# ScalarE copies the weights of ten tiles of an expert layer, and the routing of 384 tokens is cut into smaller pieces

### What does this kernel compute?

```python
logits = xf @ router_w.T
probs = jax.nn.softmax(logits, axis=-1)
topk_probs, topk_idx = jax.lax.top_k(probs, TOP_K)          # TOP_K = 2
topk_probs = topk_probs / jnp.sum(topk_probs, axis=-1, keepdims=True)
combine = jnp.zeros((N, E), dtype=x.dtype).at[jnp.arange(N)[:, None], topk_idx].add(topk_probs)
h = gelu_new(jnp.einsum('nc,ech->neh', xf, w_fc) + b_fc)    # E = 8, C = 128, H = 512
out = jnp.einsum('neh,ehc->nec', h, w_proj) + b_proj
y = jnp.einsum('nec,ne->nc', out, combine)
```

### What does the change do?

The routing of the near tokens on VectorE, until now done after tiles 2, 4, 5 and 8, is cut into pieces after tiles 2, 3, 5, 6, 7, 8 and 10; TensorE counts after tile 5 instead of tile 4. The copies of the first weights of tiles 4 to 13 go from VectorE to ScalarE, behind the activation of the tile two before. VectorE waits for the last of them before its loop.

```diff
--- before.py
+++ after.py
@@ -106,6 +106,8 @@
 REST_BEHIND = 5
 
 PRO = {0: 12, 1: RING}
+
+ACT_COPIES = range(RING, PRO[0] + 2)
 NBOUND = 3 * NE
 
 NEAR_AT = 6
@@ -981,11 +983,28 @@
                         act.wait_ge(sem("o_ready"), t - (RING - 1) + tiles_before(l))
                     act.activation(hg[:, c % RING, :], hb[:, c % 2, :], fn).then_inc(sem("hg_ready"), 1)
 
+                if l == 0:
+                    regs = [act.alloc_register(f"a_expert_{c}") for c in range(RING)]
+
+                def lay_out(t, e):
+
+                    act.wait_ge(sem("w_ready"), RING)
+                    act.wait_ge(sem("h_ready"), t - (RING - 1))
+                    act.copy(w_ring[t % RING], w_in[:, bass.ds(e, 1), :].rearrange("p e h -> p (e h)")).then_inc(sem("w_ready"), 1)
+
                 modulate(0, 0)
                 modulate(0, 1)
                 for t in range(PRO[l]):
                     modulate(0, t + 2)
                     nonlinear(0, t)
+                    if l == 0 and t + 2 in ACT_COPIES:
+                        if t + 2 == ACT_COPIES[0]:
+                            act.wait_ge(sem("slots_far"), 1)
+                        if (t + 2) % RING == 0:
+                            n = min(RING, ACT_COPIES[-1] - t - 1)
+                            act.reg_load(regs[0:n], eid[0:1, bass.ds(t + 2, n)])
+                            e = [act.snap(r, min_val=0, max_val=NE - 1) for r in regs[0:n]]
+                        lay_out(t + 2, e[(t + 2) % RING])
                     if l == 0 and t == 1:
                         router_near()
                 rounds = (T - 2) // RING
@@ -1437,7 +1456,7 @@
                             near_turned()
                         if t == 2:
                             near_logits()
-                        if t == 4:
+                        if t == 5:
                             count("near")
                 if l == 0:
 
@@ -1838,7 +1857,7 @@
                 v.wait_ge(sem("hT_used"), QUADS[g] + -(-n // 4))
                 signal(v.tensor_copy(lg[:, lo:hi, :], pl), "lg_read", NTH[g])
 
-            def choose(g):
+            def choose_first(g):
                 lo, hi, experts = GROUPS[g]
                 n = hi - lo
                 s = slice(lo, hi)
@@ -1847,6 +1866,10 @@
                     v.wait_ge(sem("tables_set"), 7 + len(GROUPS))
                 lowest(lg[:, s, :], top[:, 0, s], first[0][:, s, :], lo, hi)
                 then(v.scalar_tensor_tensor(out=lg2[:, s, :], in0=first[0][:, s, :], scalar=-3e38, in1=lg[:, s, :], op0=ALU.mult, op1=ALU.add))
+
+            def choose_second(g):
+                lo, hi, experts = GROUPS[g]
+                s = slice(lo, hi)
                 lowest(lg2[:, s, :], top[:, 1, s], first[1][:, s, :], lo, hi)
                 signal(v.tensor_tensor(chosen[:, s, :], first[0][:, s, :], first[1][:, s, :], ALU.add), "chosen", NTH[g])
 
@@ -1897,13 +1920,17 @@
                 then(v.tensor_tensor(jump[:], partial[:], base[:], ALU.subtract))
                 then(v.tensor_tensor(jump[:], jump[:], thr[:], ALU.subtract))
 
-            def plan_near():
+            def size_near():
 
                 n, inc, tot, cmp_t = row_sizes("near")
                 then(v.tensor_scalar(thr[:], left[:], -1.0, float(P), ALU.mult, ALU.add))
                 then(v.tensor_tensor(base[:], inc[:, :, n - 1], thr[:], ALU.subtract))
                 then(v.tensor_tensor(cmp_t, per_tile(base[:], n), step128[:, 0:n].unsqueeze(1).to_broadcast([P, NE, n]), ALU.is_gt))
                 v.tensor_tensor(inc, inc, tot, ALU.subtract)
+
+            def plan_near():
+
+                cmp_t = cmp_f[:, 0:NE * NA].rearrange("p (e j) -> p e j", e=NE)
                 then(v.tensor_reduce(ntile[:], cmp_t, AX.X, ALU.add))
                 running(bound[:, 2 * NE:3 * NE], ntile[:], bound[:, 2 * NE - 1:2 * NE])
                 then(v.tensor_tensor(jump[:], bound[:, 2 * NE:3 * NE], ntile[:], ALU.subtract))
@@ -1912,7 +1939,7 @@
                 then(v.scalar_tensor_tensor(out=jump[:], in0=jump[:], scalar=float(P), in1=base[:], op0=ALU.mult, op1=ALU.subtract))
                 then(v.tensor_tensor(jump[:], jump[:], thr[:], ALU.subtract))
 
-            def place(g):
+            def place_rows(g):
 
                 lo, hi, experts = GROUPS[g]
                 n = hi - lo
@@ -1925,6 +1952,11 @@
                 then(v.tensor_tensor(c, c, by_row(jump), ALU.mult))
                 then(v.tensor_tensor(q, q, by_row(base), ALU.add))
                 then(v.tensor_tensor(q, q, c, ALU.add))
+
+            def place(g):
+
+                lo, hi, experts = GROUPS[g]
+                s = slice(lo, hi)
                 for k in range(experts):
                     then(v.tensor_tensor(cand[:, s, :], pose[:, s, :], first[k][:, s, :], ALU.mult))
                     then(v.tensor_reduce(posf[:, s], cand[:, s, :], AX.X, ALU.add))
@@ -2077,7 +2109,8 @@
                     layernorm(x, xn, NA, NT, "rows_far")
                     return next_queries(0)
                 if it == 1:
-                    choose("far")
+                    choose_first("far")
+                    choose_second("far")
 
                     def change(f, dst):
                         base, a, b = f(W0) - W0, f(_up(W0)) - _up(W0), f(_down(W0)) - _down(W0)
@@ -2087,6 +2120,7 @@
                     change(_down, tsc[:, 7:8])
                     read_counts("far")
                     plan_far()
+                    place_rows("far")
                     place("far")
                     then(tile_experts(0, TFULL, NE))
 
@@ -2199,7 +2233,8 @@
                     if not last or t + 2 < T:
                         if c % RING == 2:
                             fetch(k, c + 2)
-                        lay_out(k, c + 2)
+                        if l == 1 or not isinstance(t, int) or t + 2 not in ACT_COPIES:
+                            lay_out(k, c + 2)
                     if not last or t < T:
                         bias_up(k, c)
                     if not isinstance(t, int) or t >= 2:
@@ -2210,14 +2245,23 @@
                     if l == 0:
                         if t == 2:
                             read_logits("near")
-                            choose("near")
-                        if t == 4:
+                            choose_first("near")
+                        if t == 3:
+                            choose_second("near")
+                        if t == 5:
                             read_counts("near")
+                            size_near()
+                        if t == 6:
                             plan_near()
-                        if t == 5:
+                        if t == 7:
+                            place_rows("near")
+                        if t == 8:
                             place("near")
-                        if t == 8:
+                        if t == 10:
                             signal(tile_experts(TFULL, T + 1, NBOUND), "near_experts", 1)
+                if l == 0:
+
+                    v.wait_ge(sem("w_ready"), ACT_COPIES[-1] + 1)
                 first = PRO[l] % (2 * RING)
                 lo = PRO[l] // (2 * RING)
                 hi = (T - 2 - first) // (2 * RING)
```

### Where does the old version spend its time?

One profiled execution on the slowest core, in us unless ns is written; L12 is line 12 of the kernel. 1 busy time (PEld: TensorE's weight loads), 2 busy tenths in 40 slices (PEclk: granted clock), 3 DMA queues, 4 the chain that ended last, 5 costly groups with the idle time before them and its releaser, 6 DMA issues.

```text
span 394.2 us, 7916 instructions
## 1 busy us (share of the span) xinstructions
PE 291.2 (74%) x2211; PEld 221.1 (56%) x2212; DVE 289.8 (74%) x855; ACT 174.4 (44%) x356; POOL 184.5 (47%) x317
## 2 busy tenths in 40 slices
PE   1692888767952778969679999979967903999950
PEld 1482326523231231459679999967456802999940
DVE  7678999999578999278866676625798594688840
ACT  1213593215830228965334555544536620555510
POOL 8574486580057660002377445545135762245550
PEclk9877568555795556989999999989997555899995
DMA  3299999993011112011123222167900223233310
GB/s 88 29 342 331 336 375 373 377 375 106 2 35 48 41 54 30 2 28 40 42 76 64 78 70 65 32 175 235 284 2 3 95 79 91 56 94 100 86 40 0
DMA packets 45442, 47.09 MB, mean 119 GB/s; under 512 B 11614, under 2 KB 29619, under 8 KB 45409
## 3 DMA queue, kind: packets, MB, share of 16 engines
q1 hardware_dynamic: 41424, 39.21, 32.8%
q0 software_dynamic: 3936, 7.49, 6.1%
q10 hardware_dynamic: 48, 0.00, 0.0%
HBM read 19.50 MB, written 28.09 MB: 121 GB/s over the span
## 4 chain that ended last, share of the span: by engine, by line
PE 41%; DVE 33%; issue 7%; ACT 5%; POOL 4%; DMA 4%; SPq 2%; DVEq 0%; POOLq 0%; ACTq 0%
PE ps L1407 12%; PE ps L1418 11%; DVE mx L2030 10%; PE ps L1235 3%; ACT wide L884 2%; PE ps L1218 2%; POOL rows L654 2%; DMA rows<-token_rows,posu 2%; SPq L317 2%; PE ps L1257 2%; PE ps L1391 1%; DVE ps L2291 1%; DMA xs<-rows 1%; DMA small<-in_L_attn_lnd_w 1%; PE ps L1472 1%
## 5 line engine op out<-in xcount | busy, mean ns | idle before, releaser
L666 POOL DMA_INDIRECT back<-ys,places x39 | 38.7, 991 | 68.8 <-DVE ys L2176 63.2
L654 POOL DMA_INDIRECT rows<-token_rows,posu x48 | 47.9, 997 | 42.8 <-DVE posu L1931 22.4
L1418 PE MATMUL ps<-w_out,hg 128*128 x496 | 66.1, 278 | 0.3 <-DVE ys L2176 0.3
L1418 PEld LDWEIGHTS ps<-w_out,hg 128*128 128x128 f32 x496 | 60.9, 194 | 0.6 <-issue 0.4
L982 ACT ACTIVATE hg<-hb 128x512 f32<-128x512 f32 x62 | 39.1, 630 | 39.3 <-DVE hb L2165 33.4
L2165 DVE TENSOR_TENSOR hb<-ps,b_in 128x512 f32<-128x512 f32 x62 | 42.5, 686 | 13.8 <-PE ps L1407 13.6
L2030 DVE TENSOR_REDUCE mx<-ps 128x2 f32<-128x562 f32 (+2 forms) x64 | 43.1, 740 | 0.7 <-PE ps L1199 0.6
L1407 PE MATMUL ps<-xsT,w_now 128*128 128x128 f32 x256 | 38.7, 299 | 5.0 <-DVE hb L2165 2.6
L866 ACT COPY qs<-ps 128x768 bf16<-128x768 bf16 (+1 forms) x21 | 15.3, 730 | 55.5 <-PE ps L1178 55.5
L1407 PEld LDWEIGHTS ps<-xsT,w_now 128*128 128x128 f32 x256 | 34.8, 211 | 6.2 <-issue 5.1
L666 POOL DMA_INDIRECT out<-ys,rest x23 | 22.7, 988 | 32.6 <-DVE ys L2184 27.0
(11 more groups left out here) (424 smaller groups left out, 589.4 us busy)
## 6 DMA issues: line engine op xcount, KB each, us to landing
rows<-blank SPq DMA_DIRECT2D x73, 260.0 KB, 6.4
xs<-rows SPq DMA_DIRECT2D x62, 64.0 KB, 1.8
w_in<-in_L_ffn_w_fc SPq DMA_DIRECT2D x1, 2048.0 KB, 12.1
w_in<-in_L_ffn_W SPq DMA_DIRECT2D x1, 2048.0 KB, 11.0
rest<-rows SPq DMA_DIRECT2D x23, 65.0 KB, 1.9
token_rows<-in_L_attn_x SPq DMA_DIRECT2D x1, 832.0 KB, 8.3
wmod<-in_L_wmod SPq DMA_DIRECT2D x2, 384.0 KB, 4.5
rows<-token_rows,posu POOLq DMA_INDIRECT x48, 2.4
```

The costliest lines, as they stand in the source:

```text
L654: pool.indirect_dma_start(ROWS[l], bass.IndirectOffsetOnAxis(ap=posu[:, k, j:j + 1], axis=0), token_rows[:, j, 0:WIDTH[l]], None).then_inc ...
L666: pool.indirect_dma_start(where, bass.IndirectOffsetOnAxis(ap=target[r] if l else places[:, t, :].bitcast(U32)[:, 0:1], axis=0), ys[:, r, ...
L1418: mm = pe.matmul(ps[:, 6 + c % 2, 0:D], hg[:, c % RING, n * P:(n + 1) * P], w_out[:, bass.ds(e * NB + n, 1), :], start=(n == 0), stop=(n = ...
```

### How fast was the old version?

| what | value |
|---|---|
| time, median of 3 runs (range) | 392.46 us (392.17 to 394.63) |
| the profiled execution's own time | 395.93 us |
| its span | 394.2 us, 7916 instructions |
| TensorE (PE) busy | 291.2 us (74%) |
| VectorE (DVE) busy | 289.8 us (74%) |
| ScalarE (ACT) busy | 174.4 us (44%) |
| GpSimd (POOL) busy | 184.5 us (47%) |
| L982, ScalarE, activation `hg<-hb` 128x512, x62 | 39.1 us, mean 630 ns |
| L2165, VectorE, first bias `hb<-ps,b_in` 128x512, x62 | 42.5 us, mean 686 ns |
| L2176, VectorE, second bias `ys<-ps,b_out` 128x128, x62 | 17.9 us, mean 289 ns |
| L1407, TensorE, first product, x256 and x240 | 38.7 and 32.8 us |
| L1418, TensorE, second product, x496 | 66.1 us, mean 278 ns |

### What was expected?

The prediction took GpSimd's first near row as the bound: 191.4 + 1.0 + 2.4 gives 194.8 us, or 195.3 with small waits, so it goes at about 195.6, 1.5 us earlier; hence 391.0 us, range 389.2 to 392.8.

### Faster or slower?

Faster: a run takes 0.87% less time than it did.

The changed kernel takes 389.55 us (median of 20 runs, 387.13 to 391.88) where the kernel before takes 392.89 us (20 runs, 391.26 to 395.55): ratio 0.9913, 95% interval 0.9892 to 0.9933, which is 3.4 us faster (2.6 to 4.2). On another chip it came to 388.80 against 391.41 us, ratio 0.9927 (0.9904 to 0.9950). The profiled execution took 388.97 us, its span is 387.2 us.

What follows compares the result with a forecast made beforehand.

Steps and rivals of the forecast that it cites:

- the placing: VectorE working out where the near tokens' rows go: done at 191.81 us before, forecast at 194.8 us, 195.3 with small waits.
- what the near rows waited for: GpSimd's first near row, at 197.13 us before, waits for sending tiles 4 and 5; after the change, for the placing.
- the last piece of the placing: On VectorE in tile 8, after that tile's two additions: the final part of the placing, about 2.4 us.
- tile 8's first addition: VectorE's first bias in tile 8: forecast at 191.4 us, five tiles at 1.9 us after tile 3's at 181.9.
- the two additions: VectorE's first and second bias additions in tile 8, ahead of the last piece of the placing: 1.0 us.
- a gain is kept to the end: From first near row to first near-token tile's landing, 19.6 us unchanged; then TensorE sets the pace, 1.9 us a tile.
- ScalarE has room: ScalarE's copies, estimated at 0.6 us, with 0.4 and 0.6 us of its own work, fit in 1.9 us a tile.
- the pitch: Time per tile in the stretch of the routing, taken as TensorE's 1.9 us.
- way to a slower kernel: ScalarE's activation, register load and copy stretch each tile by 0.5 us; the placing ends near 198 us, time about 394.0.

### Why was the prediction right, and where it was too small?

The time lies in the stated range (389.2 to 392.8 us) and the sign is right; the gain is about twice the forecast: 3.4 us (2.6 to 4.2) and, on another chip, 2.9 us (2.0 to 3.8), against 1.5.

**Main cause.** In the kernel before, the end of the layer hung on GpSimd's first send of a near token's row, which stood behind the late results of tiles 4 and 5; the change brings it 2.5 us forward. That this send counts is shown by a run of the kernel before in which the near rows go ahead of those two results, and nothing else moves: 2.3 us faster (ratio 0.9942, 0.9922 to 0.9962). Tile 19, the first with near tokens, waits for these rows and for TensorE's own tiles ahead of it, and these came earlier too: in the first pair of traces tile 12 starts 2.3 us and tile 19's transpose 2.65 us earlier (counted from the same VectorE instruction ahead of the tiles).

It takes both parts of the change. With ScalarE's copies alone the kernel took 0.9993 of the time before (0.9973 to 1.0013), with the smaller pieces alone 1.0012 (0.9991 to 1.0032), together 0.9913 and 0.9927. Either part alone brings the first near row forward (1.4 and 0.5 us), and in its trace TensorE still waits for the rows at tile 19 (1.36 and 1.20 us), because from the first near row to there 21.2 and 21.3 us pass instead of 19.6. With the copies alone, long blocks of routing stay ahead of a tile's bias, behind the bias now stand the activation and the copy, and so the weights, the products and the results that GpSimd sends between the near rows come late. With the pieces alone, the copies stay in VectorE's way, so the placing ends late; and the third near row took 4.0 us to land, for a reason that is not shown, which alone held GpSimd up by 1.83 us.

**Right: what the near rows waited for.** The forecast had GpSimd send the first near row late because it first had to send tiles 4 and 5, not because the placing was late; the run with the rows ahead of those tiles bears it out. In the changed kernel GpSimd waits 1.68 us for the placing instead, as forecast.

**Mis-sized: the last piece of the placing.** It was put at 2.4 us, about the whole of the former block (2.55 us), and measured 1.2 us, because the change places the rows in two tiles, 7 and 8. Counted on the clock of the kernel before (1.47 us added), tile 8's first addition came at 192.35 us, not 191.4, because five tiles took 10.7 us and not 9.5; but then the two additions took 0.8 us, the piece 1.2 and no further waits came, so the first row went at 194.65 us where 195.6 was forecast: 2.5 us won instead of 1.5. With 2.5 in its own sum the forecast would have been 390.0 us. From that row to the landing of tile 19 the forecast had 19.6 us, untouched by the change; to tile 19's transpose one trace gave 19.45 us, the other 20.8, as GpSimd there stood 1.34 us until the third near row had landed.

**Left out: the second chain.** The forecast held that from the first near row on a gain is kept to the end, and took TensorE as merely waiting for the rows. TensorE stood only 0.29 us idle at tile 19 before the change, so by that trace alone hardly any gain could have been kept with its own chain as it was. But the 0.29 us understated the room: the lower clock had hit tiles 12 and 13 in that execution (0.69 of full speed over 5.5 us). With the near rows 5.1 us earlier and tile 12 0.65 us later, the kernel before still won 2.3 us. So there was room for some 2 us, and a limit there: in that run TensorE no longer waited for the rows. How much of the 3.4 and 2.9 us needed tile 12's earlier start is not shown: no run moved TensorE's chain alone.

**Right in the main: ScalarE has room.** Its copies took 0.60 to 0.62 us, as estimated, against 0.43 us on VectorE. The Trainium skill, page "Perfetto Trace Analysis", section "Engine Utilization", gives peaks of 153.6 and 245.76 G elements a second, by which 65,536 elements would take an estimated 0.43 and 0.27 us; the trace has some 0.17 us more for each, in the same order. ScalarE itself stood 0.6 to 0.7 us idle for VectorE's bias ahead of each of the activations of tiles 7 to 9. But the pitch was not 1.9 us: the first products of tiles 8 to 11 came some 2.1 us apart, each 0.1 us after its copy had ended, as VectorE's biases and pieces of routing set the pace. The one long wait that the profile puts down to a copy, 3.1 us before tile 12, is by the program for tile 11's bias, which stood behind the 2.3 us search for the near tiles' experts. The forecast's way to a slower kernel, that ScalarE's longer chain stretches the tiles (priced at 394.0 us, though a first near row at 198.3 us adds 1.2 and gives 393.6), is not what the whole change shows, but with the copies alone it took away what VectorE's relief gave.

The Trainium skill, page "Perfetto Trace Analysis", section "Optimization Strategies", advises to optimize the engines that block the critical path while the matmul engine waits. The runs agree with one reserve: with the copies alone TensorE's waits in the stretch of the routing, the one ahead of tile 12 left out, went from 3.9 us for VectorE's biases to 3.3 us for ScalarE's copies, and the time did not move.

**Open.** How the gain divides between the two chains: in one trace of the changed kernel the two came within 0.2 us of each other, in the other the rows came last, by 2.83 us; scattering the near rows three at a time, with the last one sent 2.8 us earlier, gave 388.27 against 388.80 us, with the same ratio of 0.9927, so a further gain of half a microsecond is neither shown nor excluded. The stage gained 2.7 us in the first pair of traces, and the times 3.4 and 2.9; single executions do not settle the rest.

### What carries over to other kernels?

Where two chains meet at one instruction, a wait of 0.3 us on one of them is no measure of its room: change the length of one chain by one constant and see which way the time goes. Before moving work off a busy engine, see whether the place it moves to stands behind that same engine's output; here it did, and the move paid only with the routing cut up as well. Where a wait is put down to one engine, count in the program what the instruction waits for: here tile 12 seemed to wait for a copy that belongs to tile 13. Before pricing a piece of a split block, read in the diff where the cut lies.

### What did the runs show of the hardware that was not expected?

TensorE's granted clock fell for 3 to 4 us at a place that changed from run to run of the same work: after waits of 3.1 and 3.3 us ahead of tile 12, one trace of the changed kernel shows 0.55 of full speed for the next 3.6 us, the other 1.00 for the next 3.0 us. In the first, tile 12's first product and the one after it took 1.85 and 1.91 us, in the other 1.15 and 1.06. A delay can so cost more than itself: two more results sent ahead of the near rows brought the first of them 2.9 us later, tile 19 3.7 us and layer 0's last product 5.1 us later; after TensorE's wait of 5.16 us at tile 19 its clock was granted at 0.57 of full speed for the next 3.5 us (the lower level is 1.2 of 2.4 GHz), and the next two products took 2.02 and 1.50 us instead of 1.06.

The landing of the same scatter of 128 near rows, the third, varied: GpSimd's next instruction, which needs it, could start 2.4 us after the send in the kernel before, 3.6 us in one trace of the changed kernel and 4.1 us with the smaller pieces alone. The cause was not traced.
